# A fused graph network (layer norm, two SAGE layers, attention): order of sums, transposes and statistics

## The diff under test

Attention: one sum behind each spread from the 11th on, in place of two behind each from the 12th on; the four sums that are left come after the transposes of the next scores instead of ahead of them. SAGE: in the last pair the sums of the last group stand among the pieces of the chain of the group before it, as they do in the loop, and the last group, which has 12 filled chunks, gathers and sums 12. First stage: VectorE takes the statistics six tiles ahead (four before), TensorE transposes two tiles ahead (one before), and one indirect write by GpSimd moves from the 47th tile to the end of its loop.

```diff
+LAST_CHUNKS = -(-(EDGES - (GROUPS - 1) * GE) // P)
...
-                if tile == 46:
-                    pool.wait_ge(S4["begun"], 2)
-                    pool.wait_ge(S1["zeroed"], 48)
-                    pool.indirect_dma_start(
...
+            pool.wait_ge(S4["begun"], 2)
+            pool.wait_ge(S1["zeroed"], 48)
+            pool.indirect_dma_start(
...
-            ahead = 4
+            ahead = 6
             for tile in range(2):
                 statistics(tile)
...
             for tile in range(2, ahead):
                 statistics(tile)
-            reciprocal_pair(1)
+                if tile == 4:
+                    reciprocal_pair(1)
...
             transpose_tile(0)
+            transpose_tile(1)
...
             for tile in range(NT):
-                if tile + 1 < NT:
-                    transpose_tile(tile + 1)
+                if tile + 2 < NT:
+                    transpose_tile(tile + 2)
                 project_tile(tile)
...
-                    for k in range(CHUNKS):
+                    for k in range(CHUNKS if ahead else LAST_CHUNKS):
...
-                    if beside:
+                    if ahead:
                         next_rows(range(0, 3))
...
-                    if beside:
-                        next_rows(range(EARLY, CHUNKS))
+                    if ahead:
+                        next_rows(range(EARLY, CHUNKS if more else LAST_CHUNKS))
                         carry(n, pe.snap(done + 1))
                     project(pe, S, done, wg if last else wpr2, D + 2 * HEADS if last else 2 * D)
-                    if ahead and not beside:
-                        next_rows(range(0, EARLY))
-                        next_rows(range(EARLY, CHUNKS))
-                        carry(n, pe.snap(done + 1))
...
-                    if k == 10 and m and not scores or k == 11 and m and scores:
+                    if k == 10 and m:
                         pe.wait_ge(S3["merged"], s)
-                    if k >= 11 and scores:
-                        for q in range(2):
-                            if now:
-                                sum_rows(s, done, j, now.pop(0), scores, largest)
-                    if k >= 10 and largest and not scores:
+                    if k >= 10 and largest:
                         sum_rows(s, done, j, now.pop(0), scores, largest)
+                if scores:
+                    exchange_scores(done3)
                 while now:
                     sum_rows(s, done, j, now.pop(0), scores, largest)
-                if scores:
-                    exchange_scores(done3)
```

More of the change, by code:

```diff
@@ L433, in _ @@
                     digit_rows((tile - 21) // 2, (tile - 21) % 2)
-                if tile == 46:
-                    pool.wait_ge(S4["begun"], 2)
-                    pool.wait_ge(S1["zeroed"], 48)
-                    pool.indirect_dma_start(
-                        out=slot_rows, out_offset=bass.IndirectOffsetOnAxis(ap=slot_i[:, 0:1], axis=0),
-                        in_=rows_sorted[:, :], in_offset=None, compute_op=ALU.add).then_inc(GS["slots"], 16)
+            pool.wait_ge(S4["begun"], 2)
+            pool.wait_ge(S1["zeroed"], 48)
+            pool.indirect_dma_start(
+                out=slot_rows, out_offset=bass.IndirectOffsetOnAxis(ap=slot_i[:, 0:1], axis=0),
+                in_=rows_sorted[:, :], in_offset=None, compute_op=ALU.add).then_inc(GS["slots"], 16)
         @block.vector
@@ L641, in _ @@
                     message(tile - 1)
-                if tile % 2 and tile + ahead < NT:
+                if tile % 2 and tile + 4 < NT:
                     deviations((tile + 3) // 2)
@@ L854, in body @@
                         wait_here(sp, gathered[j], (R + 1) * (16 * EARLY))
-                        wait_here(sp, gathered_late[j], (R + 1) * (16 * (CHUNKS - EARLY)))
+                        missing = 0 if ahead else 16 * (CHUNKS - LAST_CHUNKS)
+                        wait_here(sp, gathered_late[j], (R + 1) * (16 * (CHUNKS - EARLY)) - missing)
                         load_idx(sp, S, g, j)
@@ L1167, in body @@
                         sort_rows(n, pe.snap(done + 1), pe.snap(R + 2))
-                    beside = ahead and more
                     def next_rows(chunks):
@@ L1174, in next_rows @@
                         if chunks[0] == EARLY:
-                            pe.wait_ge(gathered_late[n], (R + (1 + j)) * (16 * (CHUNKS - EARLY)))
+                            missing = 0 if more else 16 * (CHUNKS - LAST_CHUNKS)
+                            pe.wait_ge(gathered_late[n], (R + (1 + j)) * (16 * (CHUNKS - EARLY)) - missing)
                         sum_rows(n, chunks)
-                    if beside:
+                    if ahead:
                         next_rows(range(0, 3))
```

## The computation

```python
h = relu(layernorm(x))
# SAGE, twice (a relu between): mean of projected neighbours
xp = relu(h @ W_proj + b_proj)
aggr = segment_sum(xp[src], dst) / max(count, 1)
out = aggr @ W_l + b_l + h @ W_r
out = out / max(norm(out), EPS)
# then
x = x + out
h = relu(layernorm(x))
# attention, with dst and src of the graph exchanged
feats = einsum('nf,hfo->hno', h, W)
e = leaky(s_self[:, src] + s_neigh[:, dst]) * edge_weight
alpha = softmax of e over the edges of one src
x = x + relu(segment_sum(alpha * feats[dst], src) + bias)
```

## Where the time went without the edit

| What | Value |
|---|---|
| Time, median of 3 | 3551.32 us (3545.57 to 3558.17) |
| Profiled execution, its own time | 3553.19 us |
| Its span | 3551.4 us |
| Busy: TensorE, VectorE, ScalarE, GpSimd | 75%, 69%, 36%, 72% |
| Mean granted TensorE clock | 0.887 |
| SAGE gathers (L808) | x1664, mean 950 ns, idle before them 539.6 us, 518.6 of it "issue" |
| SAGE sums (L1117) | x3328, mean 432 ns, waiting 272.1 us for gathered rows |
| Attention gathers (L1321) | x882, mean 948 ns |
| Attention maxima (L1441) | x882, mean 687 ns, waiting 83.7 us for spreads (L1768) |

### Profiler output for the unedited kernel

One profiled execution on the slowest core, in us unless ns is written; L12 is line 12 of the kernel. 1 busy time (PEld: TensorE's weight loads), 2 busy tenths in 40 slices (PEclk: granted clock), 3 DMA queues, 4 the chain that ended last, 5 costly groups with the idle time before them and its releaser, 6 DMA issues. The chain is left out here.

```text
span 3551.4 us, 58128 instructions
## 1 busy us (share of the span) xinstructions
PE 2657.1 (75%) x15797; PEld 2077.3 (58%) x15797; DVE 2442.3 (69%) x6652; ACT 1264.4 (36%) x4451; POOL 2550.3 (72%) x2669
## 2 busy tenths in 40 slices
PE   5588877888887856676766766746888888888887
PEld 3466666666666645555554545535666666666665
DVE  6677888778787834444344344436999999998898
ACT  4211111111111111111111111114777777777776
POOL 5577777777777757777777777747777777777772
PEclk7799999999999978888888888867999999999999
DMA  4344444444444435555555555534444444444442
GB/s 127 115 116 116 117 121 116 118 117 117 117 117 120 117 89 139 139 137 135 139 140 139 136 139 137 139 84 108 119 115 119 117 117 116 116 117 116 114 117 55
DMA packets 280833, 424.80 MB, mean 120 GB/s; under 512 B 116420, under 2 KB 198994, under 8 KB 280658
## 3 DMA queue, kind: packets, MB, share of 16 engines
q0 software_dynamic: 126560, 337.39, 35.3%
q1 hardware_dynamic: 108146, 52.96, 5.5%
q10 hardware_dynamic: 46080, 33.90, 3.0%
HBM read 373.01 MB, written 51.00 MB: 119 GB/s over the span
## 5 line engine op out<-in xcount | busy, mean ns | idle before, releaser
L808 POOL DMA_INDIRECT big<-msg,idx x1664 | 1580.7, 950 | 539.6 <-issue 518.6
L1117 PE MATMUL bank<-big,OH 128*128 128x257 f32 x3328 | 951.6, 432 | 272.1 <-DMA big<-msg,idx 272.1
L1321 POOL DMA_INDIRECT big<-msg,gidx x882 | 835.9, 948 | 328.7 <-issue 260.9
L1117 PEld LDWEIGHTS bank<-big,OH 128*128 128x128 f32 x3328 | 683.3, 215 | 404.6 <-DMA big<-msg,idx 290.4
L1441 DVE TENSOR_REDUCE cmax<-bank 128x4 f32<-128x512 f32 x882 | 603.4, 687 | 95.1 <-PE bank L1768 83.7
L1686 ACT ACTIVATE big<-big,pr 128x64 f32<-128x64 f32 x2684 | 651.1, 340 | 0.0
L1783 PE MATMUL bank<-big,OH 128*128 128x260 f32 x1764 | 581.8, 442 | 8.9 <-ACT big L1686 5.4
L1768 PE MATMUL bank<-mixedT,sel 108*128 108x128 bf16 x3528 | 363.7, 232 | 88.3 <-ACT mixedT L1679 45.5
L1768 PEld LDWEIGHTS bank<-mixedT,sel 108*128 108x128 bf16 x3528 | 273.8, 104 | 224.0 <-DVE cmax L1441 81.9
L1783 PEld LDWEIGHTS bank<-big,OH 128*128 128x128 f32 x1764 | 322.9, 212 | 39.8 <-ACT big L1686 14.8
L1147 PEld LDWEIGHTS bank<-OH 128*98 128x98 f32 x1664 | 186.0, 167 | 146.1 <-DVE OH L972 86.8
(11 more groups left out here) (267 smaller groups left out, 3777.2 us busy)
## 6 DMA issues: line engine op xcount, KB each, us to landing
big<-msg,idx POOLq DMA_INDIRECT x1664, 2.8
big<-msg,gidx POOLq DMA_INDIRECT x882
msg<-y ACTq DMA_DIRECT2D x64, 130.0 KB
msg<-y ACTq DMA_DIRECT2D x64, 128.0 KB
root<-y ACTq DMA_DIRECT2D x64, 128.0 KB
root<-root SPq DMA_DIRECT2D x64, 128.0 KB, 2.1
xw<-in_x SPq DMA_DIRECT2D x64, 128.0 KB, 2.5
x<-x1n ACTq DMA_DIRECT2D x64, 128.0 KB
```

The lines of the kernel that those rows point to most:

```text
L808: pool.indirect_dma_start(out=G[:, j, k, 0:D], out_offset=None, in_=msg[0:NODES, :], in_offset=bass.IndirectOffsetOnAxis(ap=idx[:, j, k:k ...
L1117: ins = pe.matmul(pagg[j][:, 0:D + 1], OH[:, j, k, :], G[:, j, k, 0:D + 1], start=(k == 0), stop=False)
L1321: pool.indirect_dma_start(out=G[:, j, k, 0:D + HEADS], out_offset=None, in_=msg3[0:NODES, :], in_offset=bass.IndirectOffsetOnAxis(ap=gidx[ ...
```

## Forecast, written ahead of the run

The prediction took GpSimd's gathers to bind attention after the change, and a pair's reciprocal-to-reciprocal cycle to pace the first stage, with no engine full. Terms -36 + 37 - 2 made about nothing: 3550 us, range 3520 to 3582.

## Timing with the edit

The edit cost 0.64% of the run time.

| | before | after |
|---|---|---|
| Time, median | 3549.34 us (six runs) | 3574.78 us (six runs) |
| Ratio of after to before | | 1.0064, 95% interval 1.0053 to 1.0075 |
| Span of the profiled execution | 3551.4 us | 3573.1 us |
| First stage, to the first SAGE gather | 155.2 us | 209.6 us (+54.4) |
| First SAGE pass, to the first gather of the second | 1132.4 us | 1133.0 us (+0.6) |

A forecast was written before the change was run, and what follows sets the result against it.

The forecast's parts named there:

- The transposes two ahead lengthen the first stage: First stage: each pair's cycle takes in one more transpose and projection, 2.1 us, partly hidden; 1.6 us for 23 pairs, 37 us added.
- Attention gains 30 us by going at the gathers' pace, and 6 us of the lead that the ring of four row buffers holds: Attention: gathers then bind, some 0.6 us a step over 49 steps, about 30 us, plus some ring lead; 36 us off.
- One sum per spread, where two stood behind each, is what frees attention: Attention: with one sum per spread VectorE should lose most of its 1.6 us a step of waiting, until GpSimd's gathers bind.
- The SAGE passes gain 2 us: SAGE passes: they lose one gather each and overlap a few sums, 2 us off.
- The sum: Whole kernel: -36 for attention, +37 for the first stage, -2 for SAGE, about nothing; 3550 us expected.
- The rival: First stage: its wait for reciprocals was really for statistics, so it shortens by 10 us, kernel 3504 us; faster overall 0.31.

## Looking back

### Why the prediction was wrong

The kernel was forecast at 3550 us, no change, and took 3574.78 us, 0.64% more than before. The main cause of the measured time is the transpose two tiles ahead in the first stage. On TensorE the transpose of tile t+2 now stands in front of the projection of tile t, and for an even t it needs reciprocals that VectorE computes only behind the bias of tile t-1. The next reciprocals stand behind the bias of tile t+1, so two transposes and two projections lie between one pair's reciprocals and the next, where one of each lay before. That added 54.4 us to the first stage (155.2 to 209.6 us); attention gave back 28.0 us, the second SAGE pass 5.3. With the transposes one tile ahead again, and all else as changed, the kernel took 3520.79 us; with the transposes two ahead alone added to the kernel before, 3610.32 us (both beside 3554.38 us before).

- **The transposes two ahead lengthen the first stage: right in mechanism, too small in size, and this is the step that failed.** The forecast counted one more transpose and one more projection per pair of tiles, 2.06 us by the durations before, took 0.5 us of it as hidden, and came to 37 us. Measured are 54.4 us, 54.4/23 = 2.37 us a pair. The forecast had held TensorE's durations constant. In the longer cycle a projection took 83.6/48 = 1.74 us in place of 1.50, a transpose 29.4/46 = 0.64 in place of 0.56. The two of each that now stand in the cycle are so 2 x 0.32 = 0.64 us slower, about 15 us over 23 pairs; this is an estimate by the stage's mean durations. 2.06 + 0.64 leaves 0.33 us a pair hidden.
- **The slower matmuls came with the longer cycle.** In the stretch from 40 to 80 us TensorE was busy 21.6 us instead of 25.2, and its mean granted clock was 0.60 instead of 0.76, as it was longer at the lower of its two levels, 1.2 GHz. With the transposes two ahead alone the clock there was 0.55. With reciprocals one tile earlier, and the same transposes two ahead, it was 0.74, the first stage took 153.7 us and the kernel 3523.49 us. What lowers the clock stays open: with the transposes one ahead again TensorE waited 53.4 us for normalized rows in this stage, against 28.4 before, and a projection took only 59.9/47 = 1.27 us. The Trainium skill (TensorE: Matmul & The Clock Gate, Part 1: The HAM clock gate) states that the setting of this gate is binary, 4 or 8 of every 8 clock pulses, so half or full rate. The trace with reciprocals one tile earlier agrees, a projection of 1.91 us lying at 0.50 and two of 1.03 us at 1.00.
- **Attention gains 30 us by going at the gathers' pace, and 6 us of the lead that the ring of four row buffers holds: right in mechanism, too large.** The stream of gathers shrank by 22.4 us (1128.9 to 1106.5), and the end behind the last gather by 5.6 us, 28.0 in all. The pace was reached in full: the 881 steps from gather to gather took 1106.5/881 = 1.256 us each, and a gather's 0.951 us with the gap of 232.8/764 = 0.305 us behind it come to the same. The 5.1 us of waits for freed buffers and 5.5 us for decoded indices that are left in 1000 us are no loss beside it: these 33 waits last 0.32 us each and stand in place of that gap. The size was off in the forecast's own sum. It put 18 gathers at about 22.5 us against a step of 23.1 us, 0.6 us a step; but 18 x 1.257 us, its own figure for a gather, are 22.63 us, which leaves 0.47 us a step, 23 us over 49 steps. VectorE now waits 55.7 us in 1000 for gathered rows where it waited for spreads, the matmuls whose result it takes a maximum of. The Trainium skill (Perfetto Trace Analysis, DMA Instruction — SWDGE (GPSIMD)) states that a gather's recorded end is that of writing its descriptors, not of the transfer. The trace agrees: the last gather is recorded with 0.95 us, while the chain of work that ended last shows 4.77 us to its landing. So it is GpSimd's 0.95 us and the 0.30 us between two gathers that repeat, not the landing.
- **One sum per spread, where two stood behind each, is what frees attention: right.** With the transposes of the next scores put behind the last sums again, attention took 1158.7 us against 1156.4 us, although TensorE then idled 40.7 us in 950 us for ScalarE's copy: that idle time was off the path. All four kernels with one sum per spread took 1155.2 to 1158.7 us in attention, the two without it 1186.0 and 1192.3 us.
- **The SAGE passes gain 2 us: not shown.** The passes changed by +0.6 and -5.3 us. The run with the transposes two ahead alone, where SAGE is as before, had 1133.7 and 1073.6 us, so differences of this size appear without the change.
- **The sum.** Two terms of nearly equal size and opposite sign were forecast as nothing, 3550 us. Both were off the same way, one 17 us too small as a loss and the other 8 us too large as a gain. The measured stages add up to 21.7 us and the medians differ by 25.4, as the profiled execution of the kernel before, at 3553.19 us, lay 3.85 us above its median. The rival, a first stage that gets shorter by its earlier statistics, fell: with statistics six ahead and transposes one ahead that stage was 3.7 us shorter than before, in one profile of each.

### What to carry to other kernels

Looking further ahead on one engine in a ring of engines helps only if what it consumes is also produced earlier. Here a transpose moved one tile ahead, with its reciprocals left in place, put one more transpose and one more projection into each turn of the ring and cost 54 us. With the reciprocals moved along the loss was gone, but the longer look-ahead had gained nothing either: the first stage took 153.7 us, against 151.5 with the transposes one ahead. Before moving an instruction, follow one turn of the ring from producer to producer in the timeline and count what stands in it after the move. When a kernel has several stages and a change touches all, cut both traces at the same marks and judge each stage by itself: here -28 us and +54 us looked like one small loss.

### What the runs showed of the hardware

The lengthened cycle cost more than the work that it took in (54.4 us, against 23 x 2.06 = 47.4 us by the durations before), and TensorE's matmuls were slower in it: projections at 1.74 against 1.50 us, with a mean granted clock of 0.60 against 0.76 in the stretch from 40 to 80 us. About 15 us of the loss is put down to this by estimate; no run changed the clock alone.

Gathers issued one behind the other repeated every 1.256 us in attention, while the last of them took 4.77 us from its start to its landing.
